# Attention probabilities turned in 32x32 blocks on VectorE and placed by transfers inside SBUF, in three of four tiles

## The chip, the cores and the metric

The kernel runs on all 8 cores of one Trainium2 chip. Every core works alone on 1024 tokens (half of one of four batch entries), with its own copy of the weights. The metric is the device time of the slowest core in microseconds (us). PE is TensorE, DVE is VectorE, ACT is ScalarE, POOL is GpSimd, SP is SyncE, which issues the transfers (DMAs).

## The reference

A cross-attention layer and a feed-forward layer, each on a layer norm and with a residual. x is (4, 2048, 512), the context (4, 128, 512), with 16 heads of 32; all in float32.

```python
def _L0_xattn_ref(q, k, v, in_proj_weight, in_proj_bias, out_w, out_b):
    ...
    qp = q @ w_q.T + b_q
    kp = k @ w_k.T + b_k
    vp = v @ w_v.T + b_v
    ...
    attn = jnp.einsum('bhtd,bhsd->bhts', qh, kh) * scale
    attn = jax.nn.softmax(attn, axis=-1)
    ctx = jnp.einsum('bhts,bhsd->bhtd', attn, vh)
    ...
    out = ctx @ out_w.T + out_b
def _L0_ffn_ref(x, weight, aux_weight1, aux_weight2, bias):
    h = jnp.einsum('btc,cd->btd', x, weight)
    h = jnp.einsum('btc,cd->btd', h, aux_weight1)
    h = jnp.einsum('btc,cd->btd', h, aux_weight2)
    return jnp.tanh(h + bias)
x = x + _L0_xattn_ref(_layernorm(x, axis=-1), ctx_1024, ctx_1024, ...)
x = x + _L0_ffn_ref(_layernorm(x, axis=-1), ...)
```

## The kernel before

A core's 1024 tokens are 4 tiles of 256, each two groups of 128 rows. The order of the work on each engine is written out by hand in the table ORDER: a step is a name, a tile and a part, and each engine goes through its own list strictly in order. An instruction that must wait for another engine waits on a semaphore, and everything behind it in that engine's list waits too. LOADS is the order in which SP issues the input transfers.

The three weight matrices of the feed-forward are first multiplied into one: steps WH and W.0 form w0 x w1, steps W.1 multiply by w2. Every float32 product but the attention over the values is made of three passes over a high and a low half of its operands, so most results are split into a high half (ACT, steps ending in "hi") and a low half (DVE, steps ending in "lo").

A tile goes through these steps. XT transposes the normalised x (PE). Q.0 to Q.3 are the queries in four chunks. S.0 and S.1 are the scores of 8 heads each: 4 units of 2 heads x 2 row groups, a unit being 128 rows x 512 scores in one PSUM bank. S.1 of a tile uses the same four banks as S.0, so it waits for the exponentials of S.0. Then per unit: the row maxima (DVE, "max"), four exponentials with their row sums (ACT, "exp"), the reciprocals of the sums (DVE, "rec"), the multiplication by them (POOL, "norm"). Up to here rows are on partitions. For the product with the values the keys must be on partitions: T transposes a unit on PE into PSUM (four 128x128 transposes, line 692), and a copy (DVE or ACT, line 341) brings it into probs_t in SBUF. X.0 and X.1 multiply probs_t of each half with the values (line 703), chi and clo split the result, O.0 and O.1 project it (line 584), res adds the residual and ynorm normalises on DVE or POOL, Z transposes (line 606), F is the feed-forward product, then arg (DVE), tanh (ACT), res2 (DVE or POOL) and the store (SP, line 370). The products of queries, projection and feed-forward all have line 584, the scores 682.

probs is one buffer for both halves of one tile: exponentials of a unit wait until that unit of the tile before has been transposed. probs_t has one buffer per half: a copy into it waits for X of the tile before.

Of the kernel before, what the change touches and what calls it, by code (L numbers as in the profile page):

```python
# [60 lines left out]
w0.0 w1.0 w0.1 w1.1 x0 w0.2 bq w1.2 w1.3 w2.3 w0.3 w2.0 wk.1 ctx wk.0 w2.1 wk.2 wk.3 w2.2 wo.1 wq.2 bk wo.2 wq.0  # L61
wv.1 x1 wq.1 wq.3 wv.2 wo.0 bf x2 bv wv.3 wv.0 wo.3 bo x3
# [14 lines left out]
        hi.wv.3 qhi.0.0 fhi.1.3 qhi.0.1 qhi.0.2 hi.wo.3 qhi.0.3 xhi.1.0 xhi.1.1 hi.wv.0 exp.0.0 exp.0.1 qhi.1.0
        exp.0.2 qhi.1.1 exp.0.3 qhi.1.2 qhi.1.3 xhi.2.0 xhi.2.1 exp.0.4 exp.0.5 exp.0.6 exp.0.7 qhi.2.0 qhi.2.1
        copy.0.2 copy.0.1 hi.wo.1 copy.0.3 exp.1.0 exp.1.1 exp.1.2 exp.1.3 qhi.2.2 qhi.2.3 chi.0.0 chi.0.1 exp.1.4
        exp.1.5 exp.1.6 exp.1.7 copy.1.2 zhi.0.0 copy.1.3 xhi.3.0 xhi.3.1 exp.2.0 exp.2.1 copy.1.5 copy.1.6 copy.1.7  # L80
        tanh.0.0 qhi.3.0 exp.2.2 exp.2.3 qhi.3.1 qhi.3.2 chi.1.0 chi.1.1 exp.2.4 exp.2.5 exp.2.6 exp.2.7 copy.2.2
# [5 lines left out]
        hi.w1.0 hi.w0.1 hi.w1.1 lo.w1.1 xstat.0.0 lo.w0.2 lo.w1.2 xnorm.0.1 xnorm.0.0 lo.w1.3 lo.w2.3 hi.w2.0
        lo.w0.3 lo.w2.0 lo.wk.1 lo.ctx.0 lo.wk.0 hi.wk.2 lo.w2.1 lo.wk.2 flo.0.0 flo.0.1 lo.w2.2 flo.0.2 flo.0.3
        xlo.0.0 xlo.0.1 flo.1.0 hi.wq.2 kbias.0.0 xstat.1.0 lo.wq.1 flo.1.1 lo.wq.3 hi.wv.1 lo.wq.2 xnorm.1.0
        lo.wq.0 xnorm.1.1 hi.wo.0 klo.0.0 xstat.2.0 flo.1.2 hi.wv.2 flo.1.3 qlo.0.0 qlo.0.1 qlo.0.2 qlo.0.3 xlo.1.0  # L90
        xlo.1.1 max.0.0 max.0.1 max.0.2 xnorm.2.0 max.0.3 lo.wv.1 lo.wv.3 xnorm.2.1 qlo.1.0 qlo.1.1 rec.0.0 rec.0.1
        xstat.3.0 qlo.1.2 qlo.1.3 rec.0.2 rec.0.3 max.0.4 max.0.5 max.0.6 xlo.2.0 xlo.2.1 copy.0.0 max.0.7 rec.0.4
        vals.0.0 rec.0.5 rec.0.6 xnorm.3.1 qlo.2.0 qlo.2.1 rec.0.7 max.1.0 max.1.1 copy.0.4 copy.0.5 rec.1.0 max.1.2
        max.1.3 copy.0.6 copy.0.7 rec.1.1 rec.1.2 rec.1.3 qlo.2.2 qlo.2.3 clo.0.0 clo.0.1 copy.1.0 max.1.4 max.1.5
        max.1.6 max.1.7 rec.1.4 res.0.0 ystat.0.0 copy.1.1 ynorm.0.0 res.0.1 ystat.0.1 copy.1.4 zlo.0.0 rec.1.5
        rec.1.6 rec.1.7 max.2.0 max.2.1 xlo.3.0 rec.2.0 xlo.3.1 arg.0.0 max.2.2 max.2.3 rec.2.1 qlo.3.0 qlo.3.1
        rec.2.2 rec.2.3 clo.1.0 clo.1.1 qlo.3.2 max.2.4 copy.2.0 max.2.5 max.2.6 max.2.7 rec.2.4 rec.2.5 res.1.0
        ystat.1.0 copy.2.1 res.1.1 ystat.1.1 rec.2.6 rec.2.7 max.3.0 max.3.1 zlo.0.1 zlo.1.0 rec.3.0 copy.2.3
        max.3.2 max.3.3 qlo.3.3 copy.2.4 rec.3.1 rec.3.2 arg.0.1 arg.1.0 rec.3.3 copy.2.5 copy.2.7 ynorm.1.1 clo.2.0
        copy.3.1 max.3.4 max.3.5 clo.2.1 zlo.1.1 rec.3.4 max.3.6 max.3.7 rec.3.5 res.2.0 ystat.2.0 res.2.1 ystat.2.1  # L100
        rec.3.6 rec.3.7 res2.1.0 arg.1.1 copy.3.3 copy.3.5 copy.3.6 ynorm.2.0 clo.3.0 clo.3.1 zlo.2.0 res.3.0
        ystat.3.0 res.3.1 ystat.3.1 ynorm.3.0 ynorm.3.1 arg.2.0 zlo.2.1 arg.2.1 zlo.3.0 zlo.3.1 res2.2.1 arg.3.0
        arg.3.1 arg.3.2 res2.3.1 res2.3.2
""",
    "gpsimd": """
        lo.w1.0 lo.w0.0 lo.w0.1 xrstd.0.0 lo.wk.3 xrstd.1.0 xrstd.2.0 lo.wv.2 lo.wv.0 norm.0.0 norm.0.1 norm.0.2
        lo.wo.2 xrstd.3.0 lo.wo.3 norm.0.3 norm.0.4 norm.0.5 norm.0.6 norm.0.7 lo.wo.0 lo.wo.1 bias.0.0 norm.1.0
# [1 line left out]
        norm.1.6 norm.1.7 norm.2.0 ynorm.0.1 norm.2.1 norm.2.2 norm.2.3 bias.2.0 res2.0.0 yrstd.1.0 ynorm.1.0
        norm.2.4 norm.2.5 norm.2.6 norm.2.7 norm.3.0 norm.3.1 bias.2.1 yrstd.1.1 res2.0.1 norm.3.2 norm.3.3 norm.3.4  # L110
        norm.3.5 norm.3.6 norm.3.7 yrstd.2.0 yrstd.2.1 res2.1.1 bias.3.0 bias.3.1 ynorm.2.1 yrstd.3.0 yrstd.3.1
        res2.2.0 res2.3.0
# [674 lines left out]
```

## Time and profile before

| | |
|---|---|
| time, median of 3 runs | 153.79 us (153.72 to 154.01) |
| time of the profiled execution | 155.16 us |
| its span, slowest core (core 2) | 153.4 us |
| spans of the 8 cores | 150.6 to 153.4 us |
| busy PE / DVE / ACT / POOL | 144.4 / 112.5 / 93.5 / 79.7 us |
| DMA after 40 us | 2 to 29 GB/s until 140 us |

The span is the time from the first to the last instruction of a core; the time is somewhat more, since it includes what lies around it. A busy time is the union of an engine's instructions. Matmuls overlap, so the cost of a step on PE is read from start to start, not from the length of one instruction. The granted TensorE clock is 1.00 (2.4 GHz) throughout, but for 0.95 over the last 14 us.

### The profile page before, as it was taken

The numbers are of one execution on the slowest core, as the hardware profiler recorded it, in microseconds if no ns is written. First come the engines' busy times: TensorE is split into PE (matmuls) and PEld (weight loads), VectorE is DVE, ScalarE is ACT, GpSimd is POOL, SyncE is SP. The second block draws the span as 40 slices with busy tenths as digits, with TensorE's granted clock in tenths as the row PEclk, the third lists the DMA queues.
The fourth block names the chain that finished last, engine by engine and source line by source line (L and its number), as shares of the span: only waits on it lengthen the run. The fifth ranks groups of instructions, "written<-read, shape, count | busy, mean of one in ns | idle before, by whom it ended". The sixth has DMA issues, their size and how long they took to land.

```text
span 153.4 us, 3516 instructions; the slowest of 8 cores (150.6 to 153.4 us)
## 1 busy us (share of the span) xinstructions
PE 144.4 (94%) x1254; PEld 123.3 (80%) x1254; DVE 112.5 (73%) x239; ACT 93.5 (61%) x349; POOL 79.7 (52%) x78
## 2 busy tenths in 40 slices
PE   7979969999999899999999999999999999999980
PEld 7858846889999789978888979898878885888870
DVE  0299869699889896869987629889449977575641
ACT  4025375174569979994987995959647927105130
POOL 1462002020530599999939929199870557934130
PEclk9999999999999999999999999999999999999999
DMA  5999999999000000000000000100010010100113
GB/s 140 214 303 289 308 334 308 350 265 279 19 6 0 4 0 0 4 0 4 2 0 0 4 0 6 71 0 6 0 68 4 0 67 2 73 0 0 68 68 137
DMA packets 6784, 13.06 MB, mean 85 GB/s; under 512 B 880, under 2 KB 1136, under 8 KB 6768
## 3 DMA queue, kind: packets, MB, share of 16 engines
q1 hardware_dynamic: 6768, 12.85, 27.4%
q8 instruction: 10, 0.16, 0.4%
q14 instruction: 6, 0.05, 0.1%
HBM read 10.75 MB, written 2.10 MB: 84 GB/s over the span
## 4 chain that ended last, share of the span: by engine, by line
PE 57%; POOL 15%; DMA 9%; SPq 5%; ACT 5%; DVE 4%; issue 3%; DVEq 0%; POOLq 0%
PE ps L584 38%; DMA w_raw<-in_w 7%; POOL probs L395 6%; PE ps L692 6%; PE ps L682 5%; SPq L363 4%; PE ps L606 4%; PE ps L703 4%; POOL wo_lo L275 3%; ACT probs L421 3%; POOL x_sb L318 2%; DMA out_y<-work 2%; POOL xn L282 1%; POOL wk_lo L275 1%; DVE st L534 1%
## 5 line engine op out<-in xcount | busy, mean ns | idle before, releaser
L421 ACT ACTIVATE probs<-ps,neg_max 128x128 f32<-128x128 f32 x128 | 45.0, 404 | 6.1 <-DVE neg_max L491 6.1
L395 POOL TENSOR_TENSOR probs<-probs,rden 128x512 f32<-128x512 f32 x32 | 33.2, 1060 | 18.6 <-DVE rden L496 18.6
L421 ACT ACTIVATION_READ_ACCUMULATOR probs<-ps,neg_max 128x1 f32 x128 | 31.3, 245 | 0.0
L491 DVE TENSOR_REDUCE neg_max<-ps 128x4 f32<-128x512 f32 x32 | 20.3, 678 | 0.9 <-PE ps L682 0.9
L584 PE MATMUL ps<-xn_t,wq_hi 128*128 128x256 f32 x128 | 19.0, 282 | 0.0
L584 PE MATMUL ps<-wo_hi,ctx_o 128*128 128x512 f32 x64 | 16.9, 396 | 0.2 <-ACT ctx_o L429 0.2
L584 PEld LDWEIGHTS ps<-xn_t,wq_hi 128*128 128x128 f32 x128 | 16.7, 188 | 0.2
L692 PE MATMUL ps<-ident,probs 128*128 128x128 f32 x128 | 16.3, 274 | 0.1
L692 PEld LDWEIGHTS ps<-ident,probs 128*128 128x128 f32 x128 | 14.3, 141 | 1.2 <-DVE q L511 0.2
L584 PEld LDWEIGHTS ps<-wo_hi,ctx_o 128*128 128x128 f32 x64 | 11.7, 188 | 2.7 <-issue 0.4
L682 PEld LDWEIGHTS ps<-keys,q 32*128 32x128 f32 x384 | 11.4, 186 | 2.4 <-issue 2.4
L682 PE MATMUL ps<-keys,q 32*128 32x128 f32 x384 | 12.5, 274 | 0.3 <-ACT probs L421 0.3
L511 DVE SCALAR_TENSOR_TENSOR q<-ps,b_q,q 128x256 fp32r<-128x256 f32 x16 | 7.3, 478 | 7.2 <-ACT q L442 7.2
L386 POOL TENSOR_TENSOR rstd<-ve,minus_half 128x2 f32<-128x2 f32 x4 | 3.7, 936 | 16.1 <-DVE ve L539 16.1
L341 DVE COPY probs_t<-ps 128x512 f32<-128x512 f32 x18 | 11.9, 680 | 0.0
L341 ACT COPY probs_t<-ps 128x512 f32<-128x512 f32 x14 | 8.3, 633 | 5.9 <-PE ps L692 5.9
L525 DVE TENSOR_TENSOR work<-ps,b_f 128x512 f32<-128x512 f32 (+1 forms) x9 | 5.6, 629 | 7.3 <-issue 3.6
L270 ACT CAST w_hi<-w_raw 128x512 fp32r<-128x512 f32 x8 | 5.0, 623 | 9.8 <-DMA w_raw<-in_w_t 7.6
L330 POOL TENSOR_TENSOR work<-work,x_sb 128x512 f32<-128x512 f32 x5 | 6.5, 1298 | 8.4 <-ACT work L453 8.4
L448 ACT CAST zn_t_hi<-ps 128x512 fp32r<-128x512 f32 x6 | 3.5, 588 | 11.3 <-PE ps L606 11.3
L318 POOL TENSOR_TENSOR x_sb<-x_sb,b_o 128x512 f32<-128x512 f32 x8 | 10.2, 1292 | 0.0
L584 PE MATMUL ps<-xn_t,wq_lo 128*128 128x256 f32 x64 | 10.1, 279 | 0.0
(107 smaller groups left out, 306.5 us busy)
## 6 DMA issues: line engine op xcount, KB each, us to landing
w_raw<-in_w SPq DMA_DIRECT2D x8, 256.0 KB, 7.9
x_sb<-in_x SPq DMA_DIRECT2D x4, 512.0 KB, 13.0
...
wq_raw<-in_wq_t SPq DMA_DIRECT2D x4, 256.0 KB, 12.2
...
```

Of the source, the lines that this page charges most:

```text
L275: eng.tensor_tensor(lo[w][:, part], raw[w][:, part], hi[w][:, part].bitcast(F32), ALU.subtract).then_inc(whole_lo[w] if w in WHOLE else w_ ...
L318: eng.tensor_tensor(x_sb[t][:, s], x_sb[t][:, s], b_o[:], ALU.add).then_inc(biased, 1)
L330: eng.tensor_tensor(work[:, s, cols], work[:, s, cols], x_sb[t][:, s, cols], ALU.add).then_inc(out_done[n], 1)
L341: copy(probs_t[half][:, :, h], bank("T", t, n).rearrange("p (c t) -> p c t", c=CH)).then_inc(copied[n], 1)
L363: sp.dma_start(raw[w][:, int(k)], weight_in[w][int(k)]).then_inc(in_w[w][int(k)], 16)
L395: nc.gpsimd.tensor_tensor(probs[:, n], probs[:, n], rden[:, n].unsqueeze(2).to_broadcast([P, SLOTS, KEYS]), ALU.mult).then_inc(norm_done, 1)
L421: last = nc.scalar.activation(probs[:, n, i], by_slot(ps[:, SCORE_BANKS[n % HG]])[:, i], ACT.Exp, bias=neg_max[:, n, i:i + 1], accum_out=d ...
L491: nc.vector.tensor_reduce(neg_max[:, n], by_slot(ps[:, SCORE_BANKS[n % HG]]), AX.X, ALU.max, negate=True).then_inc(max_done, 1)
L511: nc.vector.scalar_tensor_tensor(out=q[t % 2][LO][:, c], in0=bank("Q", t, c)[:, 0:TOK], scalar=b_q[:, c:c + 1], in1=q[t % 2][HI][:, c].bit ...
L584: last = nc.tensor.matmul(dst, lhs(a, k), rhs(b, k), start=(j == 0 and k == 0), stop=(j == len(passes) - 1 and k == C - 1))
L682: last = nc.tensor.matmul(by_slot(ps[:, SCORE_BANKS[h]])[:, i], q[t % 2][a][rows, CH * half + c, s * P:(s + 1) * P], keys[b][rows, CH * ha ...
L692: last = nc.tensor.transpose(by_slot(dst)[:, i], probs[:, n, i], ident[:])
```

## The change

In tiles 0 to 2 the T steps and their copies are gone. In their place DVE transposes each unit inside probs, in 32x32 blocks (step "tp", one instruction on 128x512, line 626). A 32x32 block then has its own elements right but stands in the wrong block of the matrix, so SP moves blocks: after the fourth unit of a half, 16 transfers from probs to probs_t, one for each pair of source and destination block, of 32 partitions x 2 KB (step "move", line 428). probs is laid out by block, so that these 2 KB are contiguous. X waits for all 16. The exponentials of the next tile wait for the same 16, since they write into probs. Tile 3 keeps T and the copies.

```diff
@@ -58,61 +60,64 @@
+w1.0 w0.0 w0.2 x0 w0.1 w1.1 bq w1.2 wk.0 x1 wq.1 w0.3 w1.3 wk.1 wk.2 ctx wk.3 wq.2 wq.3 wq.0 w2.0 w2.2 bk wo.0 w2.1
...
+    "sync": """
+        move.0.0 move.0.1 move.1.0 move.1.1 move.2.0 move.2.1 store.0.0 store.0.1 store.1.0 store.1.1 store.2.0
...
+        def by_block(half):
+            return probs[:, half].rearrange("p (b h f) -> p b h f", b=BLOCKS, h=HG)
...
+        def wait_moved(eng, half, t):
+
+            eng.wait_ge(moved[half], 16 * BLOCKS * BLOCKS * count_moved(t, half))
+
+        def wait_probs_read(eng, t, n):
+
+            half = n // HG
+            if (t, half) in by_dma:
+                wait_moved(eng, half, t)
...
+            def move(t, half):
+
+                wait(sp, ready["X"], HALVES, t - 1, half)
+                sp.wait_ge(turned[half], count_moved(t, half))
+                for to in range(BLOCKS):
+                    for at in range(BLOCKS):
+                        sp.dma_start(probs_t[half][BLOCK * to:BLOCK * (to + 1), at],
+                                     by_block(half)[BLOCK * at:BLOCK * (at + 1), to].rearrange(
+                                         "p h (i k) -> p h i k", i=SLOTS)).then_inc(moved[half], 16)
...
-                wait(act, ready["T"], UNITS, t - 1, n)
+                wait_probs_read(act, t - 1, n)
...
+            def turn(t, n):
+
+                wait(dve, norm_done, UNITS, t, n)
+                half, h = divmod(n, HG)
+                last = nc.vector.transpose(by_block(half)[:, :, h], by_block(half)[:, :, h])
+                if n % HG == HG - 1:
+                    last.then_inc(turned[n // HG], 1)
...
+                if (t, half) in by_dma:
+                    wait_moved(pe, half, t)
...
-                                                probs_t[half][:, c, h], start=True, stop=True,
+                                                by_token(probs_t[half][:, :, h], c), start=True, stop=True,
```

The lists of all engines are written anew. On PE, before, the second weight product (`ps<-w_hi`, `ps<-w_lo,w_hi`, `ps<-w_hi,w_lo`: three rows of four for each of W.1.0 to W.1.3) stands ahead of the queries of tile 0 (`xn_t,wq`), around the transposes of the keys:

```order
L584 MATMUL ps<-w_hi 128x512 x4
L584 MATMUL ps<-w_lo,w_hi 128x512 x4
L584 MATMUL ps<-w_hi,w_lo 128x512 x4
L606 MATMUL ps<-ident,keys_full 128x128 x4
L584 MATMUL ps<-w_hi 128x512 x4
L584 MATMUL ps<-w_lo,w_hi 128x512 x4
L584 MATMUL ps<-w_hi,w_lo 128x512 x4
L584 MATMUL ps<-xn_t,wq_hi 128x256 x4
```

On PE now, the last queries of tile 0, the x transposes of tile 1 and the first scores (`keys,q`) come first, and the second weight product after them:

```order
L657 MATMUL ps<-xn_t,wq_hi 128x256 x4
L679 MATMUL ps<-ident,xn 128x128 x8
L755 MATMUL ps<-keys,q 128x128 x48
L657 MATMUL ps<-w_hi 128x512 x4
L657 MATMUL ps<-w_lo,w_hi 128x512 x4
L657 MATMUL ps<-w_hi,w_lo 128x512 x4
```

So W.1.0 to W.1.2 moved from ahead of S.0.0 to behind it; W.1.3 follows after S.1.0.

On DVE, before, this is the place around the row maxima (`neg_max`) of tile 3's first half, with copies out of PSUM (`probs_t<-ps`):

```order
L496 RECIPROCAL rden<-den 128x4 x2
L491 TENSOR_REDUCE neg_max<-ps 128x4 x2
L517 TENSOR_TENSOR zn_t_lo<-ps,zn_t_hi 128x512 x2
L496 RECIPROCAL rden<-den 128x4
L341 COPY probs_t<-ps 128x2x256
L491 TENSOR_REDUCE neg_max<-ps 128x4 x2
```

On DVE now, ahead of the same maxima (the rows of `neg_max` here are those of tile 3's first half) stand the last four block transposes of tile 2, and everything else that DVE does for the scores of tiles 0 to 2:

```order
L337 TENSOR_SCALAR work<-x_sb,mv,rstd 128x512
L561 RECIPROCAL rden<-den 128x4 x2
L337 TENSOR_SCALAR work<-x_sb,mv,rstd 128x512
L565 TENSOR_TENSOR ctx_o<-ps,ctx_o 128x512 x2
L626 STREAM_TRANSPOSE probs<-probs 128x4x128 x2
L561 RECIPROCAL rden<-den 128x4
L626 STREAM_TRANSPOSE probs<-probs 128x4x128
L576 SCALAR_TENSOR_TENSOR q<-ps,b_q,q 128x256 x2
L626 STREAM_TRANSPOSE probs<-probs 128x4x128
L556 TENSOR_REDUCE neg_max<-ps 128x4
L582 TENSOR_TENSOR zn_t_lo<-ps,zn_t_hi 128x512 x2
L556 TENSOR_REDUCE neg_max<-ps 128x4 x3
```

What moved: the feed-forward of tile 0 (`zn_t_lo`) now comes to DVE only after all block transposes.

On SP now, between the last load and the first stores, with what each waits for (before, the stores follow the loads at once):

```order
L413 DMA wo_raw<-in_wo_t 128x512
L428 DMA probs_t<-probs 32x512 [waits turned0]
L428 DMA probs_t<-probs 32x512 x15
L428 DMA probs_t<-probs 32x512 [waits turned1]
L428 DMA probs_t<-probs 32x512 x15
L428 DMA probs_t<-probs 32x512 [waits turned0,X_ready]
```

Six such runs of 16 are added, and all nine stores stand behind them.

## Rows read from the trace of the kernel before

**Rows 1.** The page: span, busy time of PE and DVE, chain's shares by engine.

```profile
span 153.4 us, 3516 instructions; the slowest of 8 cores (150.6 to 153.4 us)
PE 144.4 (94%) x1254; PEld 123.3 (80%) x1254; DVE 112.5 (73%) x239; ACT 93.5 (61%) x349; POOL 79.7 (52%) x78
...
PE 57%; POOL 15%; DMA 9%; SPq 5%; ACT 5%; DVE 4%; issue 3%; DVEq 0%; POOLq 0%
```

**Rows 2.** Windows: stretch, length, busy PE, PEld, DVE, ACT, POOL, clock, DMA share, GB/s.

```profile
20.00:30.00 10.00, 8.50 (x37) 6.33 (x35) 7.96 (x14) 5.64 (x11) 1.29 (x1) 1.00 0.99 336
30.00:40.00 10.00, 10.00 (x62) 8.88 (x61) 9.78 (x24) 5.78 (x11) 2.16 (x3) 1.00 0.83 236
50.00:60.00 10.00, 9.52 (x104) 8.41 (x103) 9.07 (x24) 8.80 (x45) 7.98 (x8) 1.00 0.01 2
```

**Rows 3.** The chain that ended last: start, us, what (PE steps in the middle).

```profile
110.73 2.18 PE ps L692 x20
112.91 1.86 PE ps L703 x32
114.78 1.49 PE ps L682 x46
...
116.86 5.49 PE ps L584 x24
...
138.87 1.40 PE ps L606 x12
```

**Rows 4.** Timeline of PE: start, us (first to last), line, operation, count.

```profile
24.98 1.09 PE L584 MATMUL ps<-w_hi 128*128 128x512 f32 x4
...
36.38 0.64 PE L584 MATMUL ps<-xn_t,wq_hi 128*128 128x256 f32 x4
...
43.00 1.56 PE L682 MATMUL ps<-keys,q 32*128 32x128 f32 x48
...
148.19 0.63 PE L584 MATMUL ps<-wf_hi,xn_t 128*128 128x256 f32 x4
```

**Rows 5.** Groups by line and shape: count, busy us, mean ns, idle before.

```profile
L421 ACT ACTIVATE probs<-ps,neg_max 128x128 f32<-128x128 f32 x128 | 45.0, 404 | 6.1 <-DVE neg_max L491 6.1
L395 POOL TENSOR_TENSOR probs<-probs,rden 128x512 f32<-128x512 f32 x32 | 33.2, 1060 | 18.6 <-DVE rden L496 18.6
...
L491 DVE TENSOR_REDUCE neg_max<-ps 128x4 f32<-128x512 f32 x32 | 20.3, 678 | 0.9 <-PE ps L682 0.9
...
L341 DVE COPY probs_t<-ps 128x512 f32<-128x512 f32 x18 | 11.9, 680 | 0.0
...
L511 DVE SCALAR_TENSOR_TENSOR q<-ps,b_q,q 128x256 fp32r<-128x256 f32 x16 | 7.3, 478 | 7.2 <-ACT q L442 7.2
...
L496 DVE RECIPROCAL rden<-den 128x4 f32<-128x4 f32 x32 | 4.7, 165 | 3.2 <-ACT probs L421 2.8
```

**Rows 6.** Timeline of SP, two loads: start, us in the queue, tile.

```profile
3.52 0.43 SPq L354 DMA_DIRECT2D b_q<-in_b_q  x1
...
12.60 0.48 SPq L363 DMA_DIRECT2D wq_raw<-in_wq_t  x1
```

**Rows 7.** All stores: queue time in ns (min/median/max), time to landing.

```profile
L370 SPq DMA_DIRECT2D out_y<-work x9: 332/332/431, 96.2 to 150.3; - x9
...
DMA to landing us min/median/max: 2.4/2.5/2.6
```

**Rows 8.** Tile w_raw: ns (min/median/max), first and last start.

```profile
L275 DVE TENSOR_TENSOR w_lo<-w_raw,w_hi x9: 680/684/1669, 9.0 to 24.0; 128x512 fp32r<-128x512 f32 x9
L363 SPq DMA_DIRECT2D w_raw<-in_w x8: 426/682/739, 1.2 to 11.2; - x8
L270 ACT CAST w_hi<-w_raw x8: 617/620/643, 3.5 to 23.1; 128x512 fp32r<-128x512 f32 x8
...
L270 DVE CAST w_hi<-w_raw x4: 426/427/1201, 5.3 to 15.7; 128x512 fp32r<-128x512 f32 x4
```

**Rows 9.** Tile wq_raw: the four loads of wq.

```profile
DMA to landing us min/median/max: 11.3/12.2/13.2
```

More of the change, by code:

```diff
@@ L77 @@
[L77 to L81, printed above, removed]
@@ L85 @@
+        exp.3.3 tanh.0.0 tanh.0.1 chi.2.0 chi.2.1 zhi.1.0 exp.3.4 zhi.1.1 exp.3.5 exp.3.6 exp.3.7 tanh.1.0 copy.3.2
+        tanh.1.1 copy.3.4 copy.3.6 copy.3.5 chi.3.0 chi.3.1 zhi.2.0 zhi.2.1 tanh.2.0 zhi.3.0 zhi.3.1 tanh.2.1
+        tanh.3.0 tanh.3.1 tanh.3.2
 """,
     "vector": """
[L87 to L88 removed]
@@ L89 @@
[L89 to L103, printed above, removed]
+        hi.w1.0 hi.w0.0 lo.w0.2 lo.w0.0 xstat.0.0 lo.w0.1 lo.w1.1 xnorm.0.1 hi.w1.2 xnorm.0.0 lo.w1.2 lo.wk.0
@@ L109 @@
[L109 to L112, printed above, removed]
+        lo.w1.0 xrstd.0.0 lo.wq.1 xrstd.1.0 lo.w1.3 lo.ctx.0 lo.w2.2 lo.w2.1 lo.w2.3 lo.wv.1 lo.wo.3 xrstd.2.0
+        lo.wv.2 norm.0.0 norm.0.1 norm.0.2 norm.0.3 lo.wo.2 bias.0.0 norm.0.4 norm.0.5 norm.0.6 norm.0.7 norm.1.0
@@ new lines @@
+        xrstd.3.0 norm.1.1 norm.1.2 norm.1.3 norm.1.4 norm.1.5 norm.1.6 norm.1.7 norm.2.0 bias.0.1 norm.2.1 norm.2.2
+        norm.2.3 yrstd.0.0 yrstd.0.1 norm.2.4 norm.2.5 norm.2.6 norm.2.7 bias.1.0 bias.1.1 bias.2.0 bias.2.1
+        bias.3.0 bias.3.1 yrstd.1.0 yrstd.1.1 norm.3.0 norm.3.1 norm.3.2 norm.3.3 yrstd.2.0 norm.3.4 norm.3.5
+        norm.3.6 norm.3.7 yrstd.2.1 yrstd.3.0 ynorm.3.0 yrstd.3.1 res2.3.1
+""",
+    "sync": """
+        move.0.0 move.0.1 move.1.0 move.1.1 move.2.0 move.2.1 store.0.0 store.0.1 store.1.0 store.1.1 store.2.0
+        store.2.1 store.3.0 store.3.1 store.3.2
@@ L120, in steps_of, with halves_moved_by_dma @@
         yield name, int(t) if t.isdigit() else t, int(n)
+def halves_moved_by_dma():
+    return [(t, half) for name, t, half in steps_of("sync") if name == "move"]
 def dense_banks():
@@ L139, in build, with count_moved, count_transposed, count_copied @@
     bank_of, before = dense_banks()
+    by_dma = halves_moved_by_dma()
+    def count_moved(t, half):
+        return sum(h == half and u <= t for u, h in by_dma)
+    def count_transposed(t, n):
+        return sum((u, m // HG) not in by_dma and (u, m) <= (t, n) for u in range(TILES) for m in range(UNITS))
+    def count_copied(t, n):
+        return sum((u, n // HG) not in by_dma for u in range(t + 1))
     for s in range(SUB):
@@ L226, in build @@
         max_done, exp_done, rec_done, norm_done = sem("max_done"), sem("exp_done"), sem("rec_done"), sem("norm_done")
-        copied = [sem(f"copied{i}") for i in range(UNITS)]
+        turned = [sem(f"turned{half}") for half in range(HALVES)]
+        copied = [sem(f"copied{n}") for n in range(UNITS)]
+        moved = [sem(f"moved{half}") for half in range(HALVES)]
         xn_hi, xn_lo, q_hi, q_lo = sem("xn_hi"), sem("xn_lo"), sem("q_hi"), sem("q_lo")
@@ L364, in _, with store @@
             stores = [0] * SUB
-            for t in range(TILES):
-                for n in range(SUB + (t == TILES - 1)):
-                    s, cols = part(t, n)
-                    stores[s] += 1
-                    wait(sp, out_done[n], 1, t if n < SUB else 0, 0)
-                    sp.dma_start(out[t, :, s, cols], work[:, s, cols]).then_inc(stored[s], 16)
+            def store(t, n):
+                s, cols = part(t, n)
+                stores[s] += 1
+                wait(sp, out_done[n], 1, t if n < SUB else 0, 0)
+                sp.dma_start(out[t, :, s, cols], work[:, s, cols]).then_inc(stored[s], 16)
+            def move(t, half):
[6 more added lines that the diff above has]
+                                         "p h (i k) -> p h i k", i=SLOTS)).then_inc(moved[half], 16)
+            run = {"store": store, "move": move}
+            for name, t, n in steps_of("sync"):
+                run[name](t, n)
             for s in range(SUB):
@@ L417, in exps @@
                 wait(act, max_done, UNITS, t, n)
-                wait(act, ready["T"], UNITS, t - 1, n)
+                wait_probs_read(act, t - 1, n)
                 for i in range(SLOTS):
-                    last = nc.scalar.activation(probs[:, n, i], by_slot(ps[:, SCORE_BANKS[n % HG]])[:, i], ACT.Exp,
+                    scores = by_slot(ps[:, SCORE_BANKS[n % HG]])[:, i].rearrange("p (b k) -> p b k", b=BLOCKS)
+                    last = nc.scalar.activation(unit(t, n)[:, :, i], scores, ACT.Exp,
                                                 bias=neg_max[:, n, i:i + 1], accum_out=den[:, n, i:i + 1])
@@ L697, in context @@
                 pe.wait_ge(vals_done, 1)
-                for n in range(half * HG, (half + 1) * HG):
-                    wait(pe, copied[n], 1, t, 0)
+                if (t, half) in by_dma:
+                    wait_moved(pe, half, t)
+                else:
+                    for n in range(half * HG, (half + 1) * HG):
+                        pe.wait_ge(copied[n], count_copied(t, n))
                 for c in range(CH):
```

84 lines of the change are left out of this document (56 added, 28 removed).

## The prediction

> **What bounds the kernel now.** I read the page first [rows 1]: PE is busy 144.4 of 153.4 us, and 57% of the chain that ended last is PE. Then that chain in order of time [rows 3]: from the first weight product of W.1 at 24.98 [rows 4] to the last matmul it is nearly all PE, step on step, so a step on PE costs its distance to the next: a pair of S 1.49 us per half, a T unit 2.18/5 = 0.44, X of a tile 1.86 (0.93 per half), O of a tile 5.49 (F too: the same 24 matmuls), a Z 1.40/3 = 0.47. The last matmul ends at 148.19 + 0.63 = 148.82 [rows 4]; the 4.6 us behind it are the bias, tanh, residual and store. DVE is the second engine, 112.5 us [rows 1]; in single stretches it is as full as PE, 9.78 and 9.07 of 10 us [rows 2]. So PE is the bound over the whole, but a change that gives DVE work between its maxima meets an engine with little room.
>
> **What goes.** 24 T units: 24 x 0.44 = 10.5 us of PE. 24 of the 32 copies: 14 of DVE's 18 (14 x 0.66 = 9.3 us, busy 11.9/18 each [rows 5]) and 10 of ACT's 14, which is off the path.
>
> **What comes, on DVE.** 24 block transposes. The trace has none. The nearest row by shape and type is the copy, one float32 source of 128x512: 0.66 us [rows 5], which I take. Lower end: the cast out of SBUF into SBUF, 0.43 [rows 8]; upper end: the longest 128x512 instruction of DVE, 1.67 [rows 8]. The Trainium skill (VectorE: DVE Perf Modes, section The three transpose paths) gives 311 ns for 128x128 in bf16; as an estimate, four of these are 1.24 us, and the sum below would be 14 us longer. No row here shows one.
>
> **What comes, on SP.** Six moves of 16 transfers. A transfer occupies SP's queue for 0.43 us where it is not held up [rows 6], a store out of SBUF for 0.33 [rows 7]; b_q is 2 KB and the load of wq behind it 256 KB, at 0.43 and 0.48, so size does not set it; I take 0.43 plus 0.04 between two, 0.47. A store lands 2.5 us after its issue [rows 7]. A move takes 15 x 0.47 + 2.5 = 9.6 us from the last block transpose to the landing. Lower end 15 x 0.37 + 2.5 = 8.1; upper end 15 x 0.72 + 2.5 = 13.3, with the median of the loads that found the queue full, 0.68 [rows 8].
>
> **New waits.** X waits for the move; behind it in PE's list stand queries of the tile after next. The exponentials of the next tile wait for the same move, and behind them on ACT stand the high halves of queries and x, for which DVE and then PE wait. So a half goes round in: four units of exponentials, 16 x 0.35 = 5.6 us (45.0/128 each), reciprocal 0.15, multiplication 1.04 [rows 5], transpose 0.66, move 9.6: 17.1 us. Two moves of SP are 2 x 16 x 0.47 = 15 us. DVE's own work per tile is more than either, as the next part shows. The nine stores now stand behind all six moves: the first can be issued only when the last move has been, 7.5 us after its start, and lands 2.5 later, 10.0. ynorm.1.0 needs that store's buffer, but in PE's list its Z stands behind X.2.1, which waits until 9.6 + 0.9: the move covers this; without that cover it would cost a few tenths.
>
> **What moves.** W.1, 11.4 us with the key transposes between (24.98 to 36.38 [rows 4]), 10.96 without their 0.44, goes from ahead of the first scores to behind them, where PE has holes. The loads of wq go forward for it: its last chunk is now the 21st quarter of a megabyte in LOADS (x counts two), the place that wq's first load had. That one was issued at 12.60 [rows 6] and landed about 12.2 later [rows 9], at 24.8. High half 0.62, low half 0.68 [rows 8]: queries can start at 26.1, about when the keys are done (24.98 before). Key transposes 0.44, then queries and XT as before, 36.38 to 43.00 = 6.62: S.0.0 starts at **33.2** in place of 43.0.
>
> Feed-forward of tiles 0 to 2 goes behind the scores. The lists therefore have two phases: scores, to the last block transpose (tp.2.7), and a rest.
>
> **The score phase is DVE's.** From the first maxima to tp.2.7 DVE's list holds 24 maxima x 0.63 = 15.2 us, 24 reciprocals x 0.15 = 3.5, 24 block transposes x 0.66 = 15.8, 12 query low halves x 0.46 = 5.5 [rows 5], and 31 other instructions on 128x512 (low halves, layer norms, residuals) at the copy's 0.66 = 20.5 and 7 small ones at 0.15 = 1.0. That is 61.5 us. PE's list from S.0.0 to S.3.0 holds 52 us (7 S 10.4, W.1 11, three tiles of Q at 6.62 - 0.96 = 5.7, V half an O 2.7, two XT 1.9, X.0, X.1 and O.0 9.2), and to X.2.1 another 15 (Z.0, O.1, F.0, S.3.1, X.2); the exponentials and moves go round in 17.1 us per tile, 51 for three. So DVE sets the pace. Its idle time inside: 1.3 us at the share of 98%, 6.1 at 91% [rows 2]; I take 2.5, nearer to the first, where it also had several independent chains in its list.
>
> **The rest is PE's.** Behind X.2.1: O.2, O.3, F.1 to F.3, five pairs x 5.49 = 27.5; Z.1.1, Z.2, Z.3 = 5 x 0.47 = 2.3; 7 T units 3.1; X.3 1.9: 34.8 us, as packed as PE is there now.
>
> **The sum**, on the span: 33.2 + 1.8 (S.0.0 and DVE's first maximum) + 61.5 + 2.5 + 9.6 (last move) + 0.9 (X.2.1) + 0.6 (high half) + 34.8 + 4.6 = **149.5** against 153.4. The profiled execution took 155.16 us, 1.4 more than the median 153.79, so 3.9 less gives 151.3 for its own time and **149.9** for the median. The 10.5 us taken from PE come back by 4 only, since PE waits for DVE in the score phase.
>
> The exponentials now write runs of 32, the multiplication reads by 4 x 128, X reads runs of 32: same element counts; I cost them at nothing. The cover for the first two is DVE's pace. If X took twice its time, 0.93 of the sum's X.2.1 and 1.9 of X.3 would be added, 2.8 us; below nothing I see no reason.
>
> **Rivals.**
> *SP is the bound (slower).* If each small transfer holds the queue for 0.72 us, the 96 need 69 us without a hole. The first can start about 11 us after S.0.0 (1.8, a maximum, 5.6 of exponentials, 1.04, 0.66 and two folded low halves), so the last lands at 11 + 69 + 2.5 = 82.6 against 75.4 in the sum: 156.7, time 157.1; with waits of the moves for the exponentials up to 3 more. It decides from 0.69 us per transfer on. For it: the eight w_raw loads have a median of 0.68 [rows 8]. Against: those had a queue full of 256 KB loads before them, and at the loads' 336 GB/s [rows 2] 64 KB are gone in 0.2 us. The Trainium skill (DMA: Bandwidth & Descriptors, section Bandwidth) advises transfers of 1 MiB and gives 0.95 us for one of 64 KB; if these went one at a time, 96 would take 91 us as an estimate, and the time would be near 179. Chance 0.16, of which 0.03 for that rule.
> *The block transpose is dear (slower).* At twice the copy, 1.32 us, DVE gets 15.8 us more: 165.3, time 165.7. It decides from 0.66 + 3.9/24 = 0.82 on. For it: it writes across partitions, which no row shows. Chance 0.10.
> *DVE has room (faster).* At 0.43 per transpose and no idle: 8 us less, 141.5. PE's own floor is 33.2 + 102 (52 + 15 + 34.8) + 4.6 = 140; with holes, time 142 to 146. Chance 0.18.
> *It comes out even.* DVE idles at 91% or more, and the waits of ACT add up to what PE saved: 153 to 155. For it: the many hand-overs per half. Chance 0.08.
> The forecast itself, 147 to 152.5: 0.48.
>
> **Numbers.** This kernel's runs differ by 0.2%, so 0.3 us is what can be told from no change. Faster: 0.48 + 0.18 and a part of the even case, 0.68. Same 0.06. Slower 0.26. The range 144 to 159 takes in the forecast, most of the faster case, the even case and most of SP's; outside are the dear transpose and the ends of two others, some 0.18. The likeliest case's own range is 147 to 152.5.
>
> **What the profile will show.** S.0.0 (keys,q) at about 33; a STREAM_TRANSPOSE of 0.6 to 0.7 us; SP's queue 0.33 to 0.47 per transfer of probs_t and 2 to 2.5 to landing; DVE nearly full from 35 to 99, PE with holes there and none behind; X.2.1 at 109 or so; last matmul near 145. It is wrong if the transposes or transfers cost twice, if the first scores are held by wq or by ACT, or if the holes of PE lower its clock, which is 1.00 here through holes of about a microsecond [rows 2].

## The result: slower by 5.6%, and the profile after

The changed kernel took 163.06 us (median of 4, 161.88 to 166.41) against 153.75 of the kernel before beside it: 1.056 times (95% interval 1.050 to 1.062). Forecast were 149.9 us, in a range of 144 to 159. Ratios with an interval leave out executions in which a die, or the whole chip, was clearly behind the others (of the changed kernel 163.25 and 166.41, hence 1.056 and not 163.06 to 153.75); of such an execution is the profile of the run with twelve transfers below, of which only two cores are held against each other.

The page of the profiled execution (161.88 us), against [rows 1]:

```profile
span 160.1 us, 3372 instructions; the slowest of 8 cores (156.5 to 160.1 us)
PE 141.7 (89%) x1158; PEld 118.7 (74%) x1158; DVE 120.2 (75%) x250; ACT 91.6 (57%) x344; POOL 69.9 (44%) x72
...
PE 39%; SPq 24%; DVE 12%; ACT 8%; DMA 8%; issue 4%; POOL 1%; DVEq 1%; ACTq 0%
```

PE's share of the chain falls from 57% to 39%, and SP's queue, with 5% before, holds 24%: it issues, and the others wait for it. The transfers of probs_t (line 428) by themselves, with who waited for them; they answer to the loads and stores of [rows 6, 7]:

```profile
L428 SPq DMA_DIRECT2D probs_t<-probs x96: 507/575/1575, 43.7 to 116.8; - x96
...
  ACT probs L486: 12.9, 3
  PE ps L783: 1.6, 1
...
DMA to landing us min/median/max: 2.0/2.0/3.3
```

A transfer holds the queue for 0.575 us (median), and with the 0.04 between two it is 0.62, where I took 0.47. The exponentials waited three times for a move, 12.9 us in all (the second row). The chain in order of time (start, us, what), from the first move to the last X, shows what was in series; the runs of 16 transfers are cut to their ends:

```profile
43.65 0.59 SPq L428
...
53.91 2.01 DMA probs_t<-probs
...
56.00 0.24 ACT probs L486
...
61.40 3.43 PE ps L657 x16
64.83 1.71 PE ps L755 x38
66.54 1.04 PE ps L783 x16
...
67.60 0.51 SPq L428
...
78.73 2.01 DMA probs_t<-probs
...
80.82 0.24 ACT probs L486
...
85.94 1.94 PE ps L679 x8
87.89 2.76 PE ps L755 x36
90.64 5.42 PE ps L657 x24
96.06 1.04 PE ps L783 x16
...
97.12 0.51 SPq L428
...
116.77 2.03 DMA probs_t<-probs
...
118.93 1.07 PE ps L783 x16
```

Read it as a round: move 0.0, exponentials of tile 1, queries, S.1.1, X.0.0, and only then move 1.0, which waits for X.0.0 since probs_t is single; the same again to move 2.0. The moves of half 0 start at 43.65, 67.60 and 97.12, 24.0 and 29.5 us apart. The windows (columns as in [rows 2]) show what this does to DVE and PE:

```profile
50.00:60.00 10.00, 8.24 (x90) 6.89 (x89) 7.64 (x17) 5.01 (x24) 3.74 (x4) 1.00 0.40 96
60.00:70.00 10.00, 7.16 (x98) 5.71 (x96) 7.38 (x17) 6.75 (x33) 3.23 (x4) 0.83 0.31 74
70.00:80.00 10.00, 9.17 (x92) 8.14 (x93) 7.86 (x17) 5.00 (x25) 4.25 (x4) 1.00 0.38 90
80.00:90.00 10.00, 5.23 (x54) 4.39 (x56) 6.34 (x17) 6.86 (x34) 5.51 (x5) 0.79 0.44 107
90.00:100.00 10.00, 10.00 (x88) 8.73 (x87) 7.47 (x16) 7.22 (x36) 4.35 (x6) 0.70 0.10 25
```

DVE is busy 6.3 to 7.9 of 10 us: it doesn't set the pace. PE stands still for 4.8 us in the fourth window, and the granted clock, 1.00 from 70 to 80 us, is 0.79 in that window and 0.70 in the next: from 86 to 96 us it is 0.50, which is 1.2 GHz. A pair of S takes 2.76 us there (chain, 87.89) where [rows 3] have 1.49.

### The profile page after: what moved, and what is told of

It reads as the page before. It is cut to its first block, busy times and chain, and to the rows that moved or that the text cites. A ratio compares the mean times of both kernels' runs of the same rounds, so it can differ in the third digit from the quotient of the medians.

```text
span 160.1 us, 3372 instructions; the slowest of 8 cores (156.5 to 160.1 us)
## 1 busy us (share of the span) xinstructions
PE 141.7 (89%) x1158; PEld 118.7 (74%) x1158; DVE 120.2 (75%) x250; ACT 91.6 (57%) x344; POOL 69.9 (44%) x72
## 4 chain that ended last, share of the span: by engine, by line
PE 39%; SPq 24%; DVE 12%; ACT 8%; DMA 8%; issue 4%; POOL 1%; DVEq 1%; ACTq 0%
PE ps L657 25%; SPq L428 24%; ACT probs L486 5%; DMA w_raw<-in_w_t 4%; DMA probs_t<-probs 4%; PE ps L679 3%; PE ps L783 3%; PE ps L664 3%; PE ps L755 3%; PE ps L766 2%; DVE neg_max L556 2%; DVE w_lo L300 2%; DVE st L599 1%; DVEq L600 1%; DVE xn L307 1%
## 5 line engine op out<-in xcount | busy, mean ns | idle before, releaser
L486 ACT ACTIVATE probs<-ps,neg_max 128x128 f32<-128x128 f32 x128 | 45.0, 403 | 19.8 <-DMA probs_t<-probs 12.9
L657 PE MATMUL ps<-xn_t,wq_hi 128*128 128x256 f32 x128 | 22.5, 314 | 4.5 <-DVE xn_t L571 2.6
L626 DVE STREAM_TRANSPOSE probs<-probs 128x512 f32<-128x512 f32 x24 | 15.8, 687 | 0.1
L755 PEld LDWEIGHTS ps<-keys,q 32*128 32x128 f32 x384 | 12.9, 207 | 3.5 <-issue 3.3
L518 ACT ACTIVATE work<-work 128x512 f32<-128x512 f32 (+1 forms) x9 | 5.4, 604 | 13.8 <-DVE work L590 13.8
L657 PEld LDWEIGHTS ps<-wo_hi,ctx_o 128*128 128x128 f32 x64 | 11.6, 188 | 2.3
L561 DVE RECIPROCAL rden<-den 128x4 f32<-128x4 f32 x32 | 4.9, 163 | 9.1 <-ACT probs L486 8.8
L679 PE MATMUL ps<-ident,xn 128*128 128x128 f32 x40 | 6.3, 304 | 4.8 <-DVE xn L307 4.8
L300 POOL TENSOR_TENSOR w_lo<-w_raw,w_hi 128x512 fp32r<-128x512 f32 x5 | 6.5, 1303 | 9.0 <-ACT w_hi L295 6.0
L657 PEld LDWEIGHTS ps<-xn_t,wq_lo 128*128 128x128 f32 x64 | 9.9, 214 | 0.0
L783 PE MATMUL ps<-probs_t,vals 128*32 128x256 f32 x128 | 8.2, 383 | 1.6 <-DMA probs_t<-probs 1.6
L454 POOL TENSOR_TENSOR rstd<-ve,minus_half 128x1 f32<-128x1 f32 x8 | 4.4, 552 | 11.8 <-DVE ve L620 11.8
L679 PEld LDWEIGHTS ps<-ident,xn 128*128 128x128 f32 x40 | 5.3, 157 | 5.7 <-DVE q L576 5.2
## 6 DMA issues: line engine op xcount, KB each, us to landing
x_sb<-in_x SPq DMA_DIRECT2D x4, 512.0 KB, 11.2
```

The source lines that it names most:

```text
L300: eng.tensor_tensor(lo[w][:, part], raw[w][:, part], hi[w][:, part].bitcast(F32), ALU.subtract).then_inc(whole_lo[w] if w in WHOLE else w_ ...
L486: last = nc.scalar.activation(unit(t, n)[:, :, i], scores, ACT.Exp, bias=neg_max[:, n, i:i + 1], accum_out=den[:, n, i:i + 1])
L626: last = nc.vector.transpose(by_block(half)[:, :, h], by_block(half)[:, :, h])
L657: last = nc.tensor.matmul(dst, lhs(a, k), rhs(b, k), start=(j == 0 and k == 0), stop=(j == len(passes) - 1 and k == C - 1))
L679: last = nc.tensor.transpose(dst[:, c * P:(c + 1) * P], src[:, c * P:(c + 1) * P], ident[:])
L755: last = nc.tensor.matmul(by_slot(ps[:, SCORE_BANKS[h]])[:, i], q[t % 2][a][rows, CH * half + c, s * P:(s + 1) * P], keys[b][rows, CH * ha ...
```

## The experiments

The runs were spread over several chips, on which the kernel before took 153.4 to 156.3 us; each is compared with the kernel before on its own chip, and ratios of different chips are held against each other with that reserve. The chips differ in the clock: in the executions compared, the kernel before has mean clocks of 0.99 to 1.00 on every core of the two chips of the runs with twelve transfers, and of about 0.96 on the chip of the run with four. There the clock also falls without a hole of PE: in that run it is 0.85 from 100 to 110 us, where PE is busy 10.00 of 10. "After" is the changed kernel.

**What a transfer costs.** Five groups of eight extra transfers behind the last store of the kernel before:

```diff
+            group(lambda i: sp.dma_start(
+                dst[32 * (i % 4):32 * (i % 4) + 32, 512 * (i // 4):512 * (i // 4) + 512],
+                src[32 * ((i + 1) % 4):32 * ((i + 1) % 4) + 32, 512 * (i // 4):512 * (i // 4) + 512]))
...
```

> The kernel before, with 40 extra transfers behind its last store, in five groups of eight on five lines, each group waited for before the next: inside SBUF across partitions 32 x 2 KB, the same with 32 x 256 B, then 128 partitions x 1 KB without a change of partition, then 32 x 2 KB from HBM, then inside SBUF 16 x 2 KB. Theory Q (SP's queue is held for about 0.58 us by each transfer, whatever it carries): the groups have about the same queue time, 0.5 to 0.6 us each, within 15%. Rival, the bytes: 32 x 256 B and 16 x 2 KB are at or below half of 32 x 2 KB, 128 x 1 KB about twice. Rival, the rows (a cost per partition row): 128 x 1 KB takes far longer than 32 x 2 KB, 16 x 2 KB about half, 32 x 256 B the same. Rival, the path: HBM to SBUF stays at 0.43 as the loads did, and only SBUF to SBUF is dear. The time itself says nothing, since the groups are added behind the work.

The groups in the order of that list; ns in the queue (min/median/max), first and last start:

```profile
L385 SPq DMA_DIRECT2D probs_t<-probs x8: 578/590/591, 154.4 to 158.8; - x8
...
L388 SPq DMA_DIRECT2D probs_t<-probs x8: 508/590/592, 160.8 to 165.2; - x8
...
L391 SPq DMA_DIRECT2D probs_t<-probs x8: 523/602/603, 166.9 to 171.4; - x8
...
L394 SPq DMA_DIRECT2D probs_t<-in_w_t x8: 311/420/529, 173.5 to 177.1; - x8
...
L397 SPq DMA_DIRECT2D probs_t<-probs x8: 562/589/592, 179.4 to 183.8; - x8
```

Two of the theories hold together: inside SBUF a transfer holds the queue for 0.59 to 0.60 us whether it carries 8 KB, 32 KB, 64 KB or 128 KB, in 16, 32 or 128 rows, and one of 64 KB from HBM for 0.42 (median). For the queue the count pays, not the bytes, and the loads of [rows 6] were the wrong rows to price a transfer inside SBUF.

**Fewer transfers, all else equal.** Four per move:

```diff
-                for to in range(BLOCKS):
-                    for at in range(BLOCKS):
-                        sp.dma_start(probs_t[half][BLOCK * to:BLOCK * (to + 1), at],
...
+                for at in range(BLOCKS):
+                    sp.dma_start(probs_t[half][:, at], by_block(half)[:, at].rearrange(
```

> Each move is made of 4 transfers of 128 partitions x 2 KB in place of 16 of 32 x 2 KB: the same bytes out of the same buffer into the same buffer, the same waits and order; the blocks land in wrong places, which leaves out the exchange between partition groups. Theory Q (count): a move takes 4 x 0.62 + 2 = 4.5 us instead of 11.3 to 12.2; four moves lie on the chain, so 25 us could go, but TensorE and VectorE have work of their own below that: 143 to 150 us. Rival, the bytes: the move still takes about 11 us, time 160 to 163. Rival, list order alone (X of a tile late in TensorE's list holds the next move): the waits for X.0 and X.1 stay, time 157 to 161.

0.971 (0.965 to 0.977), which is 149.3 us on a chip of 153.75: the count, as expected. It is faster than before by 2.9%, where after is slower by 5.6%. The transfers' row and the chain by engine:

```profile
L427 SPq DMA_DIRECT2D probs_t<-probs x24: 464/588/1220, 44.7 to 97.9; - x24
```

```profile
PE 65%; DVE 20%; DMA 5%; issue 2%; POOL 2%; SPq 1%; ACT 1%; DVEq 1%
```

The windows to be held against those above, then the score phase (first maximum to end of the last block transpose) of after, and last that of this run:

```profile
50.00:60.00 10.00, 9.83 (x98) 8.37 (x96) 9.89 (x24) 7.60 (x38) 5.03 (x7) 1.00 0.29 105
60.00:70.00 10.00, 7.59 (x111) 6.38 (x111) 8.49 (x20) 8.10 (x41) 5.04 (x5) 0.95 0.30 108
70.00:80.00 10.00, 9.74 (x85) 8.18 (x85) 9.20 (x22) 7.89 (x42) 5.22 (x6) 0.88 0.29 107
80.00:90.00 10.00, 10.00 (x135) 8.70 (x136) 9.80 (x22) 7.92 (x41) 4.96 (x7) 1.00 0.14 49
90.00:100.00 10.00, 10.00 (x92) 8.49 (x91) 9.60 (x18) 6.68 (x29) 8.91 (x8) 1.00 0.45 166
```

```profile
34.29:104.45 70.16, 59.96 (x603) 51.22 (x603) 56.39 (x124) 47.12 (x220) 34.01 (x33) 0.90 0.36 89
```

```profile
35.29:95.11 59.82, 56.98 (x613) 48.82 (x612) 56.13 (x124) 46.95 (x220) 34.13 (x33) 0.97 0.29 104
```

256 KB cost the queue the 0.59 us of 64 KB. Without the price of 72 transfers DVE is busy 47 of 50 us, and the phase takes 59.8 us in place of 70.2, with 56 us of DVE's work in either: the moves had stretched it. No transfer of a move is left in the chain; the 1% of SP's queue are loads. But the end comes by another path than in my sum. The last move lands at 100.4, and X.2 starts only at 105.85, behind PE's own list and without a wait. So it is in part luck that 149.3 is so near the forecast of 149.9.

**The order of the lists.** X.0.0, X.1.0 and xnorm.3.0 earlier:

```diff
-        V.0.0 S.1.0 XT.2.0 XT.2.1 Q.1.3 W.1.3 Q.2.0 Q.2.1 S.1.1 X.0.0 X.0.1 Q.2.2 Q.2.3 S.2.0 O.0.0 O.0.1 XT.3.0
-        XT.3.1 S.2.1 Q.3.0 Q.3.1 X.1.0 X.1.1 Q.3.2
+        V.0.0 S.1.0 XT.2.0 XT.2.1 Q.1.3 W.1.3 X.0.0 Q.2.0 Q.2.1 S.1.1 X.0.1 Q.2.2 Q.2.3 S.2.0 O.0.0 O.0.1 X.1.0 XT.3.0
+        XT.3.1 S.2.1 Q.3.0 Q.3.1 X.1.1 Q.3.2
...
```

> The changed kernel with X.0.0 put ahead of Q.2.0 and X.1.0 ahead of XT.3.0 on TensorE, the halves of the contexts that follow put earlier on ScalarE and VectorE, and xnorm.3.0 put right behind xnorm.3.1, ahead of the reciprocals that wait for the move. Theory L (the order of the lists holds moves 1.0 and 2.0, and with them everything): the 4.8 us hole ahead of XT.3 goes, move 1.0 starts 2 to 3 us and move 2.0 5 us earlier, time 155 to 158. Theories Q and E (the length of the moves, and the exponentials of the next tile that wait for them): a hole is only moved to another place, 160 to 162.5.

1.030 (1.024 to 1.035), between the two. The order is worth about half of the loss. The hole ahead of XT.3 is gone, but the exponentials still wait 14.2 us for moves, since two moves now stand back to back. In the chain their 32 transfers, from 56.71 on, end with the first row, the landing of the last; the next move begins with the second:

```profile
77.21 2.93 DMA probs_t<-probs
...
93.96 0.51 SPq L428
```

**Two buffers for the probabilities.**

```diff
-                wait_probs_read(act, t - 1, n)
+                wait_probs_read(act, t - 2, n)
...
+            if t % 2 == 0:
+                return probs[:, half]
+            return probs_b[:] if half == 0 else probs_c[:]
```

> The changed kernel with two buffers for the probabilities, by tiles in turn, so that the exponentials of a tile wait for the move of the tile before the last and not for that of the last. Nothing else is changed. The changed kernel stands at 1.056 times the kernel before. Theory E (moves and exponentials stand in series because they share a buffer): the exponentials no longer wait for transfers, the moves follow each other as SP can issue them, 96 x 0.62 = 60 us from about 44 and 2 more to the landing, so the last lands near 106 to 110 instead of 118.8: 0.97 to 1.00. Theory L (the moves wait for X of the tile before, because X is late in TensorE's list): moves 1.0 and 2.0 start where they did, 1.03 to 1.06. SP alone as the bound: no less than 0.97.

1.015 by the medians (158.55 to 156.23; no interval). SP's timeline (start, us, count; probs_b and probs_c belong to tile 1):

```profile
45.12 9.87 SPq L437 DMA_DIRECT2D probs_t<-probs  x16
57.86 10.56 SPq L437 DMA_DIRECT2D probs_t<-probs  x16
...
68.53 10.90 SPq L437 DMA_DIRECT2D probs_t<-probs_b  x16
...
90.45 20.18 SPq L437 DMA_DIRECT2D probs_t<-probs  x32
```

The exponentials wait for no move any more. SP pauses once, from 54.99 to 57.86 for the block transposes, and from there to 110.63 for no more than 0.42 us at a time: 80 transfers in 52.8 us, 0.66 each. The theory's mechanism held, its 0.97 to 1.00 did not come. The shared buffer was worth some 4% (1.056 to 1.015, on two chips), and behind it stands, up to the landing of move 1.1 at 91.78, the bound of my first rival: from 57.86 the chain is SP's queue, with gaps of at most 0.42 us.

**Two buffers and 48 transfers.** One move per tile, of 16 transfers with both halves:

```diff
-        move.0.0 move.0.1 move.1.0 move.1.1 move.2.0 move.2.1 store
+        move.0.1 move.1.1 move.2.1 store
...
+                        sp.dma_start(placed[BLOCK * to:BLOCK * (to + 1), :, at],
+                                     blocks[BLOCK * at:BLOCK * (at + 1), :, to]).then_inc(moved[1], 16)
```

> As the run with two buffers, and both halves of a tile in one move: 16 transfers of 32 partitions x 2 x 2 KB after the tile's eighth block transpose, so 48 transfers in place of 96 for the same bytes; and xnorm.3.0 right behind xnorm.3.1 in VectorE's list. The result is the reference's. Theory Q with E (a fixed price per transfer, and moves in series with exponentials): a move takes 10 + 2 us once per tile, SP has 30 us of transfers in all, the exponentials wait for none, VectorE is full again from 45 to 95, as the prediction had it: 0.96 to 0.985. If transfers of twice the bytes take longer (a price by bytes), as the run with two buffers or above it. Rival: X.0 now waits for the whole tile, 8 us later than its half was ready, and the wait only moves to TensorE: 1.00 to 1.03.

1.034 by the medians (161.52 to 156.23; no interval): the rival came. On PE, X.0.0 stands ahead of Q.2.2 and waited for the landing (in brackets the idle time), and behind it X ran at half speed, 3.64 us for both halves in place of 1.93; the window from 70 to 80 has a clock of 0.51:

```profile
70.65 3.64 PE L788 MATMUL ps<-probs_t,vals 128*32 128x256 f32 x32 [5.16 <-DMA probs_t<-probs]
```

So X.0 and X.1 were put behind the queries, first with W.1.3 in the gap ahead of X.0, then with W.1.3 at its old place, then with nine idle products there:

```diff
-        Q.1.3 W.1.3 Q.2.0 Q.2.1 S.1.1 X.0.0 X.0.1 Q.2.2 Q.2.3 S.2.0
+        Q.1.3 Q.2.0 Q.2.1 S.1.1 Q.2.2 Q.2.3 W.1.3 X.0.0 X.0.1 S.2.0
```

> Two buffers and one move per tile as in the run before (48 transfers), with X.0 and X.1 put later in TensorE's list: X.0.0 and X.0.1 behind Q.2.3 and W.1.3 (which itself goes behind Q.2.3), X.1.0 and X.1.1 behind Q.3.3; the halves of the contexts, of W.1.3 and of those queries follow in the same order on ScalarE and VectorE. The result is the reference's. Theory (what was left after Q and E is the place of X in TensorE's list: it stands there waiting for the landing, with queries behind it, 5.2 us ahead of X.0.0 in the run before, and the clock falls for it): the hole ahead of X.0 shrinks to 0 to 3 us, VectorE is full from 45 to 95, the last block transpose ends near 95 and the last matmul near 146: 0.96 to 0.985 of the kernel before. Rival (the hole only moves to the next wait, of S.2.0 for the exponentials or of the last X for its move): 1.00 to 1.03.

> As the run before with two buffers, 48 transfers and X.0, X.1 late, but W.1.3 back at its first place ahead of Q.2.0, and both layer norms of tile 3 behind the last block transpose of tile 1. The result is the reference's. Theory (what held that run at the time of the kernel before were two holes of TensorE of 1.3 and 1.7 us around Q.2.0, after W.1.3 had gone from there, and the half clock from 60 to 69 that followed, which kept VectorE waiting 3 us for S.1.1): S.1.1 comes some 4 us earlier, 0.97 to 0.985 of the kernel before. Rival (the hole goes to X.0, which must wait for the landing now that W.1.3 doesn't fill it, and the clock falls there): 0.99 to 1.01.

> The run beside it with 9 products of the identity with itself ahead of X.0.0, some 2 us, as work in the hole that is left there. If the clock falls in that hole, this run is faster than the one beside it by 1 to 3 us; if it doesn't, the two are the same within 0.5 us, or this one is slower by what the products delay.

1.003 (0.999 to 1.007), 0.995 (0.992 to 0.998) and 0.999 (0.996 to 1.003). The 0.96 to 0.985 that I expected didn't come in any. The second computes the whole result and is the one such version that is faster than the kernel before, by 0.5%; the idle products gave it nothing. In the first the hole only went elsewhere: PE waited 1.31 and 1.66 us around Q.2.0, where W.1.3 had stood, and its clock was 0.52 from 60 to 70.

**Is it the clock?** Products of the identity with itself in the holes of after:

```diff
+                for _ in range(FILL.get((name, t, n), 0)):
+                    nc.tensor.matmul(dense_bank(name, t, n)[:, 0:P], ident[:], ident[:], start=True, stop=True)
```

> The changed kernel with 36 products of the identity with itself, 128x128, put into the three holes of TensorE (6 ahead of Q.2.0, 8 ahead of Q.2.2, 22 ahead of XT.3.0), into banks that the next step overwrites, so that the engine has work where it stood idle. Theory C (the holes halve TensorE's clock, and the slow steps behind them, 4.9 us more from 86 to 96 and 2 from 61 to 65, lie on the chain to move 2.0): the clock is 1.00 from 80 to 100 and the time falls by 4 to 6 us, to 1.015 to 1.03 of the kernel before. Rival (the slow steps only fill time in which the next step waits for transfers anyway): the clock is held and the time stays within 1 us, 1.05 to 1.06. If the clock isn't held, nothing follows.

> The changed kernel with 22 products of the identity with itself in one place, ahead of XT.3.0, in the hole of 4.8 us; the other two fillings of the run before are left out, since one of them ran at the low clock and was late itself. Theory C (the hole halves TensorE's clock; XT.3 to X.1.0 take 10.1 us instead of 5.5, and move 2.0 waits for X.1.0): X.1.0 comes 4 us earlier and with it all that follows, 1.02 to 1.03 of the kernel before. Rival (move 2.0 waits for its block transposes as well, which come no earlier): within 1.5 us of the changed kernel, 1.045 to 1.06.

1.071 by the medians (167.26 to 156.23; no interval), and 1.061 (1.055 to 1.067). The first settles nothing, since its second filling was late and ran at half speed itself (3.78 us). In the second the filled hole held the clock, 1.00 from 70 to 110, and X.1.0 came at 91.91; but move 2.0 waited on, for block transposes of tile 2 whose exponentials waited for move 1.1:

```profile
88.56 3.17 DMA probs_t<-probs
...
91.81 0.26 ACT probs L486
...
94.20 0.63 DVE probs L626
```

In after, then, that hole's clock hides behind the moves. This form of the theory fell.

**The prediction's own length of a move.** Twelve transfers:

```diff
+                for at in range(BLOCKS):
+                    rows = BLOCK if at < 2 else 2 * BLOCK
+                    for p in range(0, P, rows):
```

> The changed kernel with 12 transfers per move in place of 16 (two of the four columns of blocks in transfers of 64 partitions), the same bytes, waits and lists; the blocks land in wrong places, which leaves out the exchange between partition groups. At 0.62 us each a move takes 11 x 0.62 + 0.6 + 2 = 9.4 us, which is what the prediction gave it (9.6). Theory A (the price of a transfer was the only error; the rest of the prediction's sum holds): 0.97 to 0.985 of the kernel before, and VectorE is full from 50 to 90. Theory B (the round from a move through exponentials, lists and back to the next move is longer than the prediction made it, whatever the price): the exponentials still wait for transfers, VectorE has holes, and the ratio is between that of 4 transfers (0.971) and of 16 (1.056), at 1.00 to 1.03.

1.002 (0.998 to 1.006), which lies in the range of theory B, and its signs are there. On core 7, whose mean clock is 1.00, the exponentials still wait 4.8 us for moves (12.9 in after), and DVE is busy 37 of 40 us from 50 to 90 (29 in after). The moves aren't quite as short as forecast either: move 1.0 takes 10.0 us on core 7 and 11.9 on core 5. What B doesn't explain is how far the cores of one execution lie apart (us from first to last instruction, mean granted clock):

```profile
core 3: 147.6 us, clock 0.995
...
core 5: 153.5 us, clock 0.954
...
core 7: 148.7 us, clock 1.000
```

Over the seven executions compared, the 38 spans of cores with a clock of at least 0.98 have a mean of 148.6 us, the 18 below 151.2; all 56 have 149.4, and the kernel before on that chip 150.8. The average core is faster. The slowest of eight, which is the metric, isn't: 151.8 on average, against 151.6 before. Cores 5 and 7 from 80 to 90 us, same program, same execution:

```profile
80.00:90.00 10.00, 8.32 (x73) 7.90 (x74) 8.04 (x20) 5.61 (x27) 4.95 (x6) 0.56 0.26 59
```

```profile
80.00:90.00 10.00, 10.00 (x136) 8.70 (x134) 9.80 (x22) 7.47 (x38) 4.97 (x7) 1.00 0.33 76
```

Ahead of XT.3 core 5's PE had been idle for 2.48 us, core 7's for 0.46. That difference begins with a transfer, not with the clock: the last one of move 1.0 landed 4.59 us after its issue on core 5 (first row) and 2.85 on core 7 (second row).

```profile
71.89 4.59 DMA probs_t<-probs
```

```profile
71.75 2.85 DMA probs_t<-probs
```

It puts XT.3 on core 5 1.9 us behind that on core 7. At the end of the queries behind it, before X.1, core 5 is 6.3 us behind: 4.4 are the halved clock. Why some transfers land so late is open. Eight idle products, four ahead of Q.2.2 and four ahead of XT.3, test it:

> The run with 12 transfers per move, with 4 products of the identity with itself, 0.9 us, ahead of Q.2.2 and 4 ahead of XT.3.0, where the cores whose clock fell had their longest holes (2.0 and 2.5 us). In the run without them seven cores took 147.6 to 151.1 us and one, at a mean clock of 0.954, 153.5. Theory C in its new form (with the moves at the predicted length the rest of the miss is the clock of the slowest core, which holes of TensorE lower): fewer cores fall below 0.98 and the ratio goes from 1.002 to 0.98 to 0.995. Rival (the clock of single cores falls without these holes, or the products delay as much as they hold): 1.00 to 1.01.

0.992 (0.989 to 0.995): work that computes nothing made the kernel 1% faster, on another chip than the run without it, but the kernel before takes 153.4 us on both. Of 80 spans 9 have a clock below 0.98, against 18 of 56. The mean of all is 149.0 in place of 149.4, the slowest of eight 150.2 in place of 151.8. Late landings are there as well, up to 4.0 us on core 6. Here the clock of the slowest core is a cost of its own.

## Why the prediction was wrong, step by step

- *S.0.0 at 33.2*: 31.60, better by 1.6. W.1 behind the first scores, and wq in time: right.
- *Block transposes 0.66 us each*: 15.8 us for 24, so 0.66: right. The estimate from the Trainium skill (VectorE: DVE Perf Modes, section The three transpose paths), 1.24 us for a unit, was too dear: these rows have a mean of 0.687.
- *A move, 9.6 us*: a term that was mis-sized. The two that the exponentials waited for in the chain took 12.3 (43.65 to 55.92) and 13.1 (67.60 to 80.74). The landing was nearer than I took, 2.0 against 2.5; the queue made it, 0.62 against 0.47 per transfer, and single transfers of 1.2 to 1.6 us. Run by run: 16 transfers 1.056, 12 transfers 1.002, 4 transfers 0.971. The dearer estimate from the Trainium skill (DMA: Bandwidth & Descriptors, section Bandwidth), 0.95 us for each transfer of 64 KB, one at a time, did not come: SP issued one each 0.62 us, and 256 KB held its queue no longer than 8 KB.
- *"The score phase is DVE's"*: the step that failed. I set the half's round, 17.1 us, and SP's 15 per tile against DVE's 20.5 (61.5/3), as three separate sums. SP alone takes 2 x 16 x 0.62 = 19.8. And the round has a wait that my new waits don't name: a move waits for X of the tile before, as probs_t is single, and X stands in PE's list behind queries and scores. So the round took 24.0 and 29.5, with not 7.5 us outside the move but 11.6 (55.92 to 67.58) and 16.4 (80.74 to 97.10). In it exponentials, reciprocals and S share their engines' lists with queries, layer norms and X of other tiles, and each waits for what stands ahead of it; of the 16.4, some 4.6 are the halved clock (XT.3 to the end of X.1.0 takes 11.2 us, and 6.5 where the hole was filled). The phase became 70.2 us instead of 64.0, though DVE's work in it was less than my sum, 56.4 against 61.5: its idle time was 13.8 us and not 2.5. Two buffers take the exponentials out of the round (1.015), an earlier X shortens it (1.030), short moves take it out of the chain (0.971).
- *The last move, 9.6 behind the last block transpose*: 14.3 (104.45 to 118.80). SP was still issuing the move ahead of it, which gave 3.1 us, and its own length of 11.2 the other 1.6.
- *Holes of PE lower its clock*, named as what would make it wrong: they did, 0.70 to 0.83 in three windows of after. Filling one hole of after bought nothing, since moves held the end; with short moves it bought 1%.
- *The rest, 34.8 us and a tail of 4.6*: from the last landing to the end 41.3 us (118.8 to 160.1), against 40.9 in the sum. Right: the whole miss lies ahead of X.2.1, whose move landed at 118.8 and not at 108.6.

On the span, the 10.6 us from 149.5 to 160.1 are so 6.2 of the score phase and 4.7 of the last move; the other terms add up to -0.3.

Of the rivals, "SP is the bound" had the engine but not the mechanism: I let it decide from 0.69 us per transfer on, in a queue without pauses. At 0.62 the queue paused for X, 3.2 and 7.9 us, and was the bound all the same, since it stood in a round.

With moves near the forecast length the average core gains 1.4 to 1.8 us of the 3.9 forecast. Most of the rest lies in what I counted from: 153.4 us was the slowest core of an execution slower than the median, and the average of the kernel before is 150.7 to 150.8 on those chips. My absolute 149.5 is what the average core took (149.4 and 149.0), in part by luck, as S.0.0 came 1.6 early and DVE's work was 5 us less.

Open stays why single transfers, up to two in a move, hold the queue for 1.0 to 1.6 us. No run issued part of the moves from another engine's queue, so whether that would halve the price of a move isn't shown.
